# First attention worked in pairs of heads, with row-tiled scores and biases spread by products

### What is the reference?

```python
def _L0_xattn_ref(x, y, ...):
    y_dca, y_main = y[:, -16:, :], y[:, :-16, :]
    kv_dca = (y_dca @ Wkv_dca + bkv_dca).reshape(b, DCA, 2, H, HD)
    k_dca = _ln(kv_dca[:, :, 0], kn_dca_w, kn_dca_b)
    v_dca = kv_dca[:, :, 1]
    q = _ln((x @ Wq + bq).reshape(b, s1, H, HD), qn_w, qn_b)
    kv = concatenate([y_main @ Wk + bk, y_main @ Wv + bv]).reshape(b, s2, H, 2 * HD)
    k, v = _ln(kv[..., :HD], kn_w, kn_b), kv[..., HD:]
    ctx = softmax(q k^T * HD**-0.5) v            # per head, 359 keys
    ctx_dca = softmax(q k_dca^T * HD**-0.5) v_dca   # per head, 16 keys
    return (ctx + ctx_dca) @ Wo + bo

x = x + _L0_xattn_ref(_layernorm(x), ctx_1024, ...)
x = x + _L0_ffn_ref(_layernorm(x), ...)
x = x + _L1_xattn_ref(_layernorm(x), ctx_1024, ...)
x = x + _L1_ffn_ref(_layernorm(x), ...)
```

### What does the change do?

Heads are taken two at a time. A pair's two scores are products over only their own 32 rows, into two banks; the queries are no longer spread into zeros by GpSimd. One maximum covers both heads. The 359 main probabilities stay unscaled: the reciprocals of their sums are spread and transposed by TensorE, and multiply the output of the value product; the 16 last probabilities are scaled to match. Both transposed tiles of a pair are copied by ScalarE. The last 16 keys come first in the tile, their values go by ScalarE instead of DMA, and the biases of keys, queries and last keys reach all partitions by products with ones.

```diff
+        sbank = ctx.enter_context(nc.psum_tensor("a0_s", [P, 4, 512], FP32))
+        ptbank, mbank, obank = [bank("pt0"), bank("pt1")], bank("m"), bank("o")
...
-            sp.wait_ge(d_raw, 2)
-            for b in range(B):
-                sp.dma_start(vals[KR - ND:KR, b, KT - 1, :], vd[b * ND:(b + 1) * ND, :]).then_inc(vd_patch, 16)
-            sp.wait_ge(vd_patch, 16 * B)
...
-                pool.tensor_tensor(qT[:, G * c:G * c + G, :], q_all[:, c % 2, :].unsqueeze(1).broadcast_to([P, G, S]),
-                                   head_rows[:, :].unsqueeze(2).broadcast_to([P, G, S]), ALU.mult).then_inc(q_ready, 1)
...
+            act.dma_start(rows[:, :, :], A["a0_rows"]).then_inc(rows_at, 16)
...
+                act.activation(vals[0:ND, b, 0, :], dvals[32 * b:32 * b + ND, :], ACT.Copy).then_inc(dca_vals, 1)
...
+            def exp(k):
+                act.wait_ge(maxes, k + 1)
+                if k >= 2:
+                    act.wait_ge(pts, 2 * (k - 1))
+                act.activation(dcas[:, k % 2, :, :], dcas[:, k % 2, :, :], ACT.Exp)
+                for j in range(2):
+                    h = 2 * (k % 2) + j
+                    ins = act.activation(probs[:, k % 2, j, main], sbank[0:S, h, main], ACT.Exp, bias=nmax[:, k % 2, 0, j:j + 1],
+                                         accum_out=sums[:, (k // 2) % 2, 0, h:h + 1])
+                ins.then_inc(exps, 1)
+            def pt_taken(k):
+                n = k // 2
+                if n >= 2:
+                    act.wait_ge(pvs, n - 1)
+                for j in range(2):
+                    act.wait_ge(pts, 2 * k + j + 1)
+                    act.activation(probsT[:, n % 2, :, 2 * (k % 2) + j, :], ptbank[j][0:KR, 0:KT * S].rearrange("p (t s) -> p t s", t=KT), ACT.Copy).then_inc(pt_out, 1)
+                if k % 2:
+                    if n >= 2:
+                        act.wait_ge(o_done, n - 1)
+                    act.activation(shares[:, n % 2, :], ptbank[1][:, KT * S:KT * S + S], ACT.Copy).then_inc(shares_out, 1)
...
+            for i in range(3):
+                act.wait_ge(biases, i + 1)
+                act.activation(bias[:, i, :], sbank[:, i, :], ACT.Copy).then_inc(bias_out, 1)
+            act.activation(sums[:, 1, 0, 0:1], ident[0:S, 0:1], ACT.Sqrt, scale=0.0)
...
+            def max_(k):
+                dve.wait_ge(scores, k + 1)
+                link.mark(dve.tensor_reduce(nmax[:, k % 2, 1, :], pair_scores(k, dca), AXX, ALU.max, negate=True))
+                dve.tensor_reduce(nmax[:, k % 2, 0, :], pair_scores(k, main), AXX, ALU.max, negate=True)
+                link.wait()
+                dve.tensor_tensor(dcas[:, k % 2, :, :], pair_scores(k, dca), nmax[:, k % 2, 1, :].unsqueeze(2).broadcast_to([S, 2, ND]),
+                                  ALU.add).then_inc(maxes, 1)
+            def last_keys(k):
+                n, mine = (k // 2) % 2, in_group(k)
+                dve.wait_ge(exps, k + 1)
+                link(dve.tensor_reduce(sums[:, n, 1, mine], dcas[:, k % 2, :, :], AXX, ALU.add))
+                link(dve.reciprocal(rsum[:, n, :, mine], sums[:, n, :, mine]))
+                if k % 2:
+                    dve.tensor_copy(spread_r[:, n, :].rearrange("s (g d) -> s g d", g=G), rsum[:, n, 0, :].unsqueeze(2).broadcast_to([S, G, HD0]))
+                for j in range(2):
+                    h = 2 * (k % 2) + j
+                    ins = dve.tensor_scalar(probs[:, k % 2, j, dca], dcas[:, k % 2, j, :], rsum[:, n, 1, h:h + 1], sums[:, n, 0, h:h + 1], ALU.mult, ALU.mult)
+                ins.then_inc(ready, 1)
...
+                dve.tensor_tensor(oT[:, n % NG, :], obank[:, 0:S], shares[:, n % 2, :], ALU.mult).then_inc(o_done, 1)
...
-                    dve.tensor_scalar(probs[:, h % 4, 0:NM], probs[:, h % 4, 0:NM], rsum[:, h % 4, 0:1], None, ALU.mult)
-                    dve.tensor_scalar(probs[:, h % 4, NM:KV], probs[:, h % 4, NM:KV], rsum[:, h % 4, 1:2], None, ALU.mult).then_inc(pnorms, 1)
...
+            for k in range(PAIRS):
+                b, s = k // HP, k % HP
+                ahead = b + 1 < B
+                if ahead and s == 0:
+                    dve.wait_ge(pre.ctxT_in[b + 1], CTX_LOADS)
+                    tnorm.begin(dve, link, x_all[:, b + 1, :])
+                if k:
+                    last_keys(k - 1)
+                if k + 1 < PAIRS:
+                    max_(k + 1)
...
+            def broadcast_biases():
+                pe.wait_ge(rows_at, 32)
+                pe.wait_ge(set_, 1)
+                for i in range(3):
+                    pe.matmul(sbank[:, i, :], ones[:, :], rows[:, i, :], start=True, stop=True).then_inc(biases, 1)
...
+            def score(k):
+                b, s = k // HP, k % HP
+                c = s // 2
+                pe.wait_ge(chunk_out, NG * b + c + 1)
+                if k == 0:
+                    pe.wait_ge(v_out, 2)
+                if k == 1:
+                    pe.wait_ge(v_out, 3)
+                    pe.wait_ge(row_steps, raw_at(DK, 0))
+                if k >= 2:
+                    pe.wait_ge(exps, k - 1)
+                for j in range(2):
+                    h = 2 * (s % 2) + j
+                    rows = slice(HD0 * h, HD0 * h + HD0)
+                    ins = pe.matmul(sbank[0:S, h, 0:KV], qT[rows, c, :], keysT[rows, c, :], start=True, stop=True)
+                ins.then_inc(scores, 1)
+            def pt(k):
+                n = k // 2
+                for j in range(2):
+                    if k:
+                        pe.wait_ge(pt_out, 2 * k - 1 + j)
+                    else:
+                        pe.wait_ge(chunk_out, j + 1)
+                    if j == 1 and k % 2 == 0 and n:
+                        pe.wait_ge(shares_out, n)
+                    if j == 0:
+                        pe.wait_ge(ready, k + 1)
+                    for t in range(KT):
+                        ins = pe.transpose(ptbank[j][0:KR, t * S:(t + 1) * S], probs[:, k % 2, j, t * KR:(t + 1) * KR], ident[0:S, 0:S])
+                    if j == 1 and k % 2:
+                        ins = pe.transpose(ptbank[1][:, KT * S:KT * S + S], spread_r[:, n % 2, :], ident[0:S, 0:S])
+                    ins.then_inc(pts, 1)
...
+            keep_warm(pe, ptbank[1], ident, WARM)
+            broadcast_biases()
+            keep_warm(pe, ptbank[1], ident, WARM_KEYS)
+            pe.wait_ge(centred, 2)
+            keys(0, 0)
+            tokens(0)
+            keys(1, 0)
+            dca_keys()
+            keys(2, 0)
+            pe.wait_ge(w_q, 16)
+            queries(0)
+            pe.wait_ge(w_v, 32)
+                values(t, 0)
+            chunk(0, 0)
+            chunk(1, 0)
+            score(0)
+            chunk(2, 0)
+            chunk(3, 0)
+
...
+            for k in range(PAIRS):
+                b, s = k // HP, k % HP
+                ahead = b + 1 < B
+                if k + 1 < PAIRS:
+                    score(k + 1)
+                if k:
+                    pt(k - 1)
+                if k % 2 and k >= 3:
+                    pv((k - 3) // 2)
+                if ahead:
+                    if s == 0:
+                        pe.wait_ge(pre.ctxT_in[b + 1], CTX_LOADS)
+                        keys(0, b + 1)
+                        dca_values()
+                    if s == 1:
+                        keys(1, b + 1)
+                        tokens(b + 1)
+                    if s == 2:
+                        queries(b + 1)
+                    if s == 3:
+                        keys(2, b + 1)
+                    if s in (4, 5, 7):
+                        values((4, 5, 7).index(s), b + 1)
+                    if s >= 6:
+                        chunk(s - 6, b + 1)
+                elif s < 2:
+                    chunk(s + 2, b)
+                if b and s in (2, 3):
+                    for g in (2 * s - 4, 2 * s - 3):
+                        out(g, b - 1)
+                if b == B - 1 and s >= 5:
+                    out(s - 5, b)
+            pt(PAIRS - 1)
+            pv(GROUPS - 1)
```

More of the change, by code:

```diff
@@ L153, in phase_attention0 @@
     SCALE = float(HD0) ** -0.5
[L154 to L157, removed]
+    PAIRS, HP = B * H // 2, H // 2
+    GROUPS = B * NG
+    WARM, WARM_KEYS = 16, 24
+    K0, K1, K2, QU, DK = range(5)
+    ORDER = [(K0, 0), (K1, 0), (DK, 0), (K2, 0), (QU, 0)] + [(u, b) for b in range(1, B) for u in (K0, K1, QU, K2)]
+    KEY_UNITS = (K0, K1, K2)
+    FIRST = KR - ND
+    DROWS = 32 * (B - 1) + ND
+    KB, BQ, DKB, VB, DVB, BO = range(6)
+    CTX_LOADS = 16 * 2
     with ExitStack() as ctx:
@@ L220, in act_takes, with nth @@
[L220 to L232, removed]
+        unit_rows = {K0: FIRST, K1: KR, K2: KR, QU: S, DK: DROWS}
+        def nth(u, b):
+            return ORDER.index((u, b)) + 1
@@ new lines, in keys_so_far, with values_so_far, tokens_so_far, chunks_so_far @@
+        def keys_so_far(t, b):
+            return KT * b + t + 1
+        def values_so_far(t, b):
+            return t + 1 if b == 0 else KT * b + t + 2
+        DCA_VALUES = KT + 1
```

(185 more changed lines are left out.)

554 lines of the change are left out of this document (203 added, 351 removed).

### What did one profiled run look like?

One profiled execution on the slowest core, in us unless ns is written; L12 is line 12 of the kernel. 1 busy time (PEld: TensorE's weight loads), 2 busy tenths in 40 slices (PEclk: granted clock), 3 DMA queues, 4 the chain that ended last, 5 costly groups with the idle time before them and its releaser, 6 DMA issues. The chain is left out here.

```text
span 410.8 us, 6170 instructions; the slowest of 8 cores (400.0 to 410.8 us)
## 1 busy us (share of the span) xinstructions
PE 357.6 (87%) x2095; PEld 274.7 (67%) x2095; DVE 271.6 (66%) x634; ACT 202.0 (49%) x695; POOL 122.7 (30%) x149
## 2 busy tenths in 40 slices
PE   6899839886987999889999999999887878699996
PEld 5324424452455766778788878888776667699974
DVE  1677915979975785876866587667546169598610
ACT  1126611792573683966756676565434162286400
POOL 1034470559203463432222323223022066200000
PEclk9699968996999999999999999999998999699999
DMA  6989940000000001900531030103079162000001
GB/s 166 307 236 269 187 79 0 2 2 0 1 2 1 2 1 34 253 22 0 145 113 52 2 103 2 51 2 102 4 203 319 79 187 89 0 2 2 1 3 43
DMA packets 17171, 31.48 MB, mean 77 GB/s; under 512 B 4722, under 2 KB 5234, under 8 KB 17140
## 3 DMA queue, kind: packets, MB, share of 16 engines
q1 hardware_dynamic: 16372, 30.13, 26.2%
q10 hardware_dynamic: 768, 0.95, 1.0%
HBM read 30.56 MB, written 0.46 MB: 76 GB/s over the span
## 5 line engine op out<-in xcount | busy, mean ns | idle before, releaser
L932 POOL TENSOR_TENSOR a_msq<-a_msq,a_eps 125x4 f32<-125x4 f32 (+1 forms) x32 | 13.1, 411 | 95.1 <-ACT a_squares L959 95.0
L959 ACT ACTIVATE a_squares<-a_proj 125x128 bf16<-125x128 f32 (+1 forms) x112 | 29.7, 292 | 10.5 <-PE a_proj L1294 10.4
L934 POOL TENSOR_TENSOR a_root<-a_msq,neg_half 125x4 f32<-125x4 f32 (+1 forms) x32 | 33.8, 1057 | 2.5
L652 PEld LDWEIGHTS a_pt<-ident,a_probs 112*125 112x125 f32 x96 | 14.3, 194 | 24.8 <-DVE a_probs L563 21.5
L1135 DVE TENSOR_TENSOR a_probsT_lo<-a_pt,a_probsT_hi 125x336 fp32r<-125x336 f32 x31 | 15.5, 500 | 22.5 <-ACT a_probsT_hi L990 22.5
L990 ACT ACTIVATE a_probsT_hi<-a_pt 125x336 fp32r<-125x336 f32 x31 | 14.5, 469 | 28.9 <-PE a_m L1294 23.5
L652 PE MATMUL a_pt<-ident,a_probs 112*125 112x112 f32 x96 | 17.6, 294 | 9.6 <-DVE a_probs L563 6.7
L1104 DVE TENSOR_TENSOR a_kn<-a_proj,a_root 125x512 f32<-125x512 f32 (+1 forms) x28 | 19.3, 689 | 8.8 <-POOL a_root L934 8.7
L959 ACT ACTIVATION_READ_ACCUMULATOR a_squares<-a_proj 125x1 f32 (+1 forms) x112 | 24.8, 224 | 0.0
L562 DVE TENSOR_SCALAR a_probs<-a_probs,a_rsum 112x359 f32<-112x359 f32 x32 | 21.7, 677 | 1.1
L981 ACT ACTIVATE a_probs<-a_s,a_nmax 112x375 f32<-112x375 f32 x32 | 19.1, 596 | 4.0 <-DVE a_nmax L1123 4.0
(11 more groups left out here) (398 smaller groups left out, 1162.4 us busy)
## 6 DMA issues: line engine op xcount, KB each, us to landing
pre_wq_loaded<-in_L_xattn_Wq SPq DMA_DIRECT2D x4, 1024.0 KB, 11.9
a_wo_loaded<-in_L_xattn_Wo SPq DMA_DIRECT2D x4, 1024.0 KB, 9.1
pre_late_w_gate_loaded<-in_L_ffn_W_gate SPq DMA_DIRECT2D x1, 2752.0 KB, 16.0
pre_late_w_up_loaded<-in_L_ffn_W_up SPq DMA_DIRECT2D x1, 2752.0 KB, 22.9
f_w_down_loaded<-in_L_ffn_W_down SPq DMA_DIRECT2D x1, 2560.0 KB, 10.9
pre_wk_loaded<-in_L_xattn_Wk SPq DMA_DIRECT2D x4, 512.0 KB, 8.9
a_wv<-in_L_xattn_Wv SPq DMA_DIRECT2D x4, 512.0 KB, 5.2
a_wq<-in_L_xattn_Wq SPq DMA_DIRECT2D x1, 1024.0 KB, 13.5
```

The lines of the kernel that those rows point to most:

```text
L652: ins = pe.transpose(ptbank[0:KR, t * S:(t + 1) * S], probs[:, h % 4, t * KR:(t + 1) * KR], ident[0:S, 0:S])
L934: pool.tensor_tensor(root[0:rows, m % 4, :], msq[0:rows, m % 4, :], neg_half[0:rows, :].broadcast_to([rows, G]), ALU.pow).then_inc(roots, 1)
L959: ins = act.activation(squares[0:rows, m % 4, cols], unit_bank(m)[0:rows, cols], ACT.Square, scale=SCALE, accum_out=msq[0:rows, m % 4, j:j ...
```

### How fast was the old version?

| | us |
|---|---|
| median of 3 runs | 410.94 (410.13 to 418.12) |
| profiled execution, span of the slowest core (5) | 410.8 |
| first score starts (core 5) | 37.44 |
| residual add of the second row, start | 127.13 |

### What did the forecast say?

The first attention overlaps nothing later, so its savings come off the end, with TensorE pacing its first row and ScalarE its second. Savings of 13 (hole) + 6 (loop) + 1 (setup) = 20 us gave 391 us, range 383 to 400.

### Faster or slower?

The edit cost 5.1% of the run time.

The kernel after takes 432.03 us (median of 4 runs, 431.09 to 433.02) against 411.52 us before; the ratio is 1.0514, with a 95% interval of 1.0474 to 1.0554. It is slower by 5%. In some executions half of the chip shows a lower granted clock and the time is several per cent longer; they are in the medians and ranges and not in the ratios.

The account below looks back on a forecast made before the run.

Parts of the forecast that it names:

- TensorE stays near 5 us a pair in the first row: First attention's loop, first batch row: TensorE also makes the other row's keys, queries, values; 8 x 5 us.
- The strongest way to the other side: Pair loop: every pair waits through its chain in turn, 6 us a pair; about 427 us; slower given 0.02.
- the sum of the pair loop: Loop over heads: 8 x 5 + 8 x 3.2 + 5 us of tail = 71 us, 6 us less than some 77.
- The hole of 10.6 us at the DMA copy of the last keys' values: First attention: copy and queue disappear, 11 us saved, plus an estimated 2 us for no TensorE restart.
- the 2 us added for a restart: First attention, at the DMA hole: estimated 2 us saved because TensorE need not restart after a pause.
- Setup gains 1 us: Before the first score: simpler biases and no second key chain, against 24 more warming and three bias products; 1 us gained.
- ScalarE sets the pace in the second row, 3.2 us a pair: Loop's second batch row: ScalarE, with about 2.8 us of new-pair work, sets the pace; counted as 8 x 3.2 us.
- The whole second row with its tail: End of the first attention's loop: 8 x 3.2 us for the pairs plus 5 us of tail.

### Why was the prediction wrong?

The kernel was forecast at 391 us, 5% faster; it took 432.03, 5% slower. The main cause: VectorE's order in the pair loop. It takes the second row's projection out of PSUM, centres it and works on its variances before it finishes the softmax sums of the current pair. But TensorE issues in order: projection, next score, transposes of the pair, next projection. So the transposes wait for VectorE, which has waited for the projection, and the two engines take turns. Moving VectorE's next-row work behind the sums, and nothing else, brought 412.17 us: the ratio to the kernel before fell from 1.0514 to 0.9962. This is called the reordered kernel here. Its loop over the first row takes 34.7 us in the median of the cores, where the kernel after takes 59.4 and the kernel before 43.9.

- *"TensorE stays near 5 us a pair in the first row"*: this is the step that failed. It takes the sum of TensorE's work for its pace, 40 us for eight pairs. It holds only if TensorE has no wait in the turn; in the trace it waited 20.2 us for the sums from 40 to 126 us, in nine waits, and the eight pairs took 59.4 us, 7.4 each. Reordered they took 34.7 us, 4.3 each.
- *The strongest way to the other side was named*: that each pair waits through its chain in turn, 6 us a pair, 427 us. On the profiled core pairs three to eight took 8.0 us each (39.8 us for five). But the reason given was another, room for two pairs in place of four heads, plus keys delayed by the warming products. The room is the same in the reordered kernel, at 4.4 us a pair over the same five. So the forecast 427 us came near by luck, with another mechanism. It was given a chance of 0.02, and that was the mistake: the durations of every engine were summed, and the order in which each engine meets its waits was not followed through one turn.
- *The clock was left out of the sum of the pair loop.* With TensorE waiting in each turn its granted clock stood at 0.73 from 40 to 110 us; a row projection then took 3.78 us, not 1.89, which lengthens the turn in which VectorE waits. Filling the waits with spare products raised the clock to 0.93 and the kernel took 421.4 us. The Trainium skill says of this clock ("TensorE: Matmul & The Clock Gate", "What's actually happening") that the default state is throttled and activity releases the throttle; the trace agrees, 0.93 against 0.73 with the same waits filled. Against the reordered kernel 10 of 22.7 us remain at that clock (ratios 1.0205 and 1.0514 less 0.9962, of 411.5 us), so the clock is a follower that about doubles the loss, and not its root. The same order of VectorE put into the kernel before cost 9 us (422.48 us) with the clock at 0.94.
- *The hole of 10.6 us at the DMA copy of the last keys' values, forecast to give 13 us*: the wait did go, but the term was mis-sized. The kernel before without the copy took 404.48 us, 8 us less. VectorE's idle time of 10.58 us held TensorE's wait of 6.83 us and, behind it, a projection of 3.78 us at the lowered clock, which has to be made in any case (1.98 us without the hole). No run shows the 2 us added for a restart; what the pause cost in clock was already in the 10.58 us.
- *"Setup gains 1 us"*: zero. The first score is at 37.8 us in the median of the cores before and after. The 24 warming products delay the keys, but without them the keys started at 13.7 us at half clock, 3.72 us each for 1.89, and the first score came no sooner. Yet without them the last residual add came at 140.7 us in place of 145.4, and the kernel took 426.2 and 428.0 us in its two fastest executions, against 431.1 to 433.0. So they were no help, and seem to have cost some 5 us by a way into the loop that isn't shown.
- *"ScalarE sets the pace in the second row, 3.2 us a pair"*: it never did. From the eleventh to the sixteenth pair's score the kernel after takes 24.6 us on the profiled core (113.24 to 137.88), 4.9 us a pair, and ScalarE waits for TensorE's transposes in each, 0.27 to 3.39 us. In one of these turns the four products with the output weights lie ahead of the next score in TensorE's queue, 3.50 us at the lowered clock at 123.22 us. The whole second row with its tail was forecast at 31 us; it took 48.3 in the median of the cores, more than the 43.0 of the kernel before.
- *The rest of the missing gain.* The reordered kernel should have been at 391 us and was at 412. In the loop all that is missing lies in the second row: 51.0 us in place of 31, while the first row, 34.7, was faster than the 40 forecast. GpSimd's weight splits run beside VectorE there: with them held back the second row took 43.8 us, and the last residual add came at 115.2 us in place of 123.5. One VectorE scaling of 16 elements took 4.6 us beside them. But the kernel before has the same splits in its second row (one of its scalings took 3.96 us, usually 0.41), so they belong to the 43.0 us from which the gain was reckoned and can't be counted as missing gain; what they cost there wasn't measured. Why the pairs are no faster than single heads in the second row, 43.8 us even without the splits, isn't taken apart.
- *What the change does bring*: row-tiled scores run side by side. The two scores of a pair take 0.89 us together, where one head took 0.80. That agrees with the Trainium skill ("TensorE: Matmul & The Clock Gate", "Part 3: Packing small matmuls"), which says that products placed in different row groups run at the same time. VectorE's busy time over the whole kernel also fell, from 271.6 to 254.9 us. Neither made up for the waits.

### What carries over to other kernels?

Before summing what a software-pipelined turn costs, write down the order of each engine for one turn and follow one value through all of them: if engine X drains a product of this turn before it finishes the step that lets the producer go on, the two take turns whatever their loads. Put work that serves the current item ahead of work that waits for the producer, even where the producer's bank is then freed later. A tensor engine that waits in each turn may lose its clock as well: in the kernel after it stood at 0.73, and filling the waits gave back about half of the loss; in the kernel before with the same order it stood at 0.94, and the waits alone cost 9 us. And compare the stages one by one: the reordered kernel is as fast as the kernel before as a whole, with a first row 9 us shorter and a second row 8 us longer.

### What did the runs show of the hardware?

- Small VectorE instructions stood still beside large GpSimd ones: two of 0.49 us in total took 5.59 us beside a GpSimd subtraction of 4.50 us (128x2048), and 4.28 us in the kernel after beside two of 2.34 and 1.89 us. The Trainium skill ("SBUF — State Buffer", "SBUF: two separate sides") has VectorE and GpSimd share a pair of ports as an exclusive lock: of a GpSimd instruction and one of certain kinds of VectorE's, the one that starts first holds it for its whole length. The trace agrees in length, as the 5.59 us span the whole 4.50 us subtraction. The maxima, which read PSUM, kept their 0.90 us in the same stretch.
- The granted clock differed between cores doing the same work at the same time: with the same 24 warming products, the first tokens were normalised from 18.1 us (core 0) to 22.3 us (core 1) in one execution; from 5 to 20 us the granted clock was 1.00 on core 0 and 0.77 on core 1.
